# Four one-hot matrices of a summing step: three on VectorE, the fourth on GpSimd

## The diff under test

The one-hot buffer's first three matrices are made by VectorE in one operation of 128x384; the fourth is made by GpSimd, which adds the tile's first node to the row 0 to 127 and compares it with the rows' nodes. GpSimd waits, as VectorE does, for the matmuls of two steps before; TensorE waits for both. GpSimd reads the tile's first node from a small buffer that ScalarE fills with one copy of one column per step, when the step's load has landed.

```diff
@@ -1605,10 +1605,12 @@
     onehot = wk.f32(2 * B4 * P).rearrange("p (r t n) -> p r t n", r=2, t=B4)
     ring = wk.f32(ROUND * B4 * SENT).rearrange("p (r t f) -> p r t f", r=ROUND, t=B4)
     sums = s.arena[0:F, 0:NTP * P]
-    names = ("onehot_ready", "part_ready", "added", "kept")
-    onehot_ready, part_ready, added, kept = (s.sem("sum_" + n) for n in names)
+    first = wk.f32(ROUND)
+    names = ("onehot_ready", "pool_ready", "taken", "part_ready", "added", "kept", "first_ready")
+    onehot_ready, pool_ready, taken, part_ready, added, kept, first_ready = (s.sem("sum_" + n) for n in names)
     landed = [s.sem(f"sum_landed{k}") for k in range(ROUND)]
     PART = 0
+    HERE = B4 - 1
     places = s.scattered.rearrange("(g p t) f -> p g (t f)", p=P, t=B4)
 
     def loads(base):
@@ -1634,11 +1636,23 @@
             for k in range(ROUND):
                 sp.wait_ge(landed[k], 16 * (PAIRS // ROUND))
 
+        @block.gpsimd
+        def _(pool):
+            def tick(base, b):
+                q = base + b
+                wait(pool, part_ready, q - 1)
+                pool.wait_ge(first_ready, q + 1)
+                pool.sem_inc(taken, 1)
+                nc.gpsimd.tensor_scalar(onehot[:, b % 2, HERE], s.iota_row[:, :], first[:, b:b + 1],
+                                        ring[:, b, HERE, TAG + 1:SENT], ALU.add, ALU.is_equal).then_inc(pool_ready, 1)
+            rounds(pool, tick, 0, total=PAIRS)
+
         @block.tensor
         def _(pe):
             def tick(base, b):
                 q = base + b
                 pe.wait_ge(onehot_ready, q + 1)
+                pe.wait_ge(pool_ready, q + 1)
                 wait(pe, added, q)
                 for i in range(B4):
                     m = nc.tensor.matmul(s.bank(PART + b % 2)[0:F, 0:P], ring[:, b, i, 0:F], onehot[:, b % 2, i, :],
@@ -1655,6 +1669,7 @@
                 act.load([at], s.pair_tile[0:1, bass.ds(q, 1)])
                 to = bass.ds(act.snap(at, min_val=0, max_val=(GROUPS_E - 1) * B4), B4)
                 act.wait_ge(landed[b], loads(base))
+                nc.scalar.copy(first[:, b:b + 1], s.pair_first[:, bass.ds(q, 1)]).then_inc(first_ready, 1)
                 wait(act, kept, q)
                 nc.scalar.copy(s.sorted_weight[:, to], ring[:, b, :, C])
                 nc.scalar.copy(s.sorted_dst[:, to], ring[:, b, :, TAG])
@@ -1674,9 +1689,9 @@
                 if live(base, b, 0, PAIRS):
                     wait(dve, part_ready, base + (b - 1))
                     dve.wait_ge(landed[b], loads(base))
-                    v.scalar_tensor_tensor(out=onehot[:, b % 2], in0=ring[:, b, :, TAG + 1:SENT].broadcast_to((P, B4, P)),
+                    v.scalar_tensor_tensor(out=onehot[:, b % 2, 0:HERE], in0=ring[:, b, 0:HERE, TAG + 1:SENT].broadcast_to((P, HERE, P)),
                                            scalar=s.pair_first[:, bass.ds(q, 1)],
-                                           in1=s.iota_row[:, :].unsqueeze(1).broadcast_to((P, B4, P)),
+                                           in1=s.iota_row[:, :].unsqueeze(1).broadcast_to((P, HERE, P)),
                                            op0=ALU.subtract, op1=ALU.is_equal).then_inc(onehot_ready, 1)
                 if isinstance(base, int) and base + b == 1:
                     v.memset(sums, 0.0).then_inc(added, 1)
```

## The program it belongs to

```python
row, col = (edge_index[0], edge_index[1])
alpha = jnp.concatenate([x[row], x[col]], axis=-1) @ weight
alpha = edge_attr[:, None] * alpha
sums = jax.ops.segment_sum(alpha, row, num_segments=num_node)
counts = jax.ops.segment_sum(jnp.ones((row.shape[0],)), row, num_segments=num_node)
out = sums / jnp.maximum(counts, 1.0)[:, None]
return out + bias
```

## The kernel as it stood

| | |
|---|---|
| time, median of 3 runs | 9653.89 us (9653.75 to 9654.64) |
| profiled execution, time and span | 9658.47 us, 9656.8 us |
| VectorE's one-hot operations (L1677) | 6925.4 to 7508.9 us, x488, median 751 ns |
| VectorE's adds (L1686) | x488, median 280 ns |
| ScalarE's copies in the pass (L1659) | 128x4, mean 197 ns |
| loads (L1631), issue to landing | 2.1 us median |

### Profiler output for the unedited kernel

How to read it: one execution, slowest core, us unless ns; L and a number is a source line. 1 busy time by engine, 2 the same in 40 slices (tenths; PEclk the granted TensorE clock), 3 DMA queues, 4 the chain that set the end, 5 groups by cost and what they waited for, 6 DMA issues and landing times. The chain is left out here.

```text
span 9656.8 us, 169875 instructions
## 1 busy us (share of the span) xinstructions
PE 5949.5 (62%) x30694; PEld 5069.5 (52%) x30695; DVE 5442.4 (56%) x16949; ACT 1787.8 (19%) x6630; POOL 6231.4 (65%) x6478
## 2 busy tenths in 40 slices
PE   4444444476999999998633333333388644444467
PEld 4444444445777777777533333333377644444455
DVE  6544444425777777777655555555488533333344
ACT  0000000012444444444200000000133110010011
POOL 7777777722777777772177777777400177777776
PEclk5555555556999999999755555555699555555555
DMA  5111111101222222221122121222244111111122
GB/s 145 26 27 27 27 27 27 41 8 49 53 54 53 53 53 53 54 53 34 36 52 53 52 53 53 52 52 52 60 119 119 30 27 27 27 27 27 27 31 33
DMA packets 568074, 452.79 MB, mean 47 GB/s; under 512 B 267251, under 2 KB 457508, under 8 KB 567365
## 3 DMA queue, kind: packets, MB, share of 16 engines
q0 software_dynamic: 208464, 223.84, 11.9%
q1 hardware_dynamic: 343409, 221.79, 9.7%
q10 hardware_dynamic: 16132, 6.40, 0.3%
HBM read 363.49 MB, written 86.42 MB: 47 GB/s over the span
## 5 line engine op out<-in xcount | busy, mean ns | idle before, releaser
L1735 POOL DMA_INDIRECT work<-x_saved,work x1564 | 1482.0, 948 | 1234.9 <-DMA work<-arena 758.5
L1517 POOL DMA_INDIRECT scattered<-work x1664 | 1639.1, 985 | 844.5 <-issue 506.2
L209 POOL DMA_INDIRECT work<-message_table,work x1664 | 1604.6, 964 | 826.2 <-issue 505.9
L421 POOL DMA_INDIRECT work<-in_x_dram,work x1564 | 1492.5, 954 | 487.5 <-issue 475.7
L1546 PE MATMUL psum<-X,work 128*128 x3328 | 817.1, 424 | 1338.0 <-DVE work L1584 1289.1
L1779 PE MATMUL psum<-work 128*128 x3904 | 939.6, 426 | 979.2 <-SPq L1754 901.1
L501 PE MATMUL psum<-work 128*128 x3904 | 934.4, 423 | 933.9 <-SPq L372 899.8
L1546 PEld LDWEIGHTS psum<-X,work 128*128 128x128 f32 x3328 | 740.8, 327 | 1414.4 <-issue 1414.4
L1779 PEld LDWEIGHTS psum<-work 128*128 128x128 f32 x3904 | 863.9, 328 | 1059.0 <-issue 1055.2
L501 PEld LDWEIGHTS psum<-work 128*128 128x128 f32 x3904 | 863.2, 328 | 1005.2 <-issue 1002.1
L1850 DVE TENSOR_SCALAR work<-work,arena 128x128 f32<-128x128 f32 x1952 | 549.9, 356 | 1114.4 <-PE psum L1779 968.2
(11 more groups left out here) (309 smaller groups left out, 8321.0 us busy)
## 6 DMA issues: line engine op xcount, KB each, us to landing
work<-scattered SPq DMA_DIRECT2D x488, 136.0 KB, 2.1
work<-reset_rows SPq DMA_DIRECT2D x416, 128.0 KB, 3.1
work<-rel_rows SPq DMA_DIRECT2D x416, 128.0 KB, 3.2
work<-message_table,work POOLq DMA_INDIRECT x1664
scattered<-work POOLq DMA_INDIRECT x1664, 2.3
work<-in_x_dram,work POOLq DMA_INDIRECT x1564, 2.5
work<-x_saved,work POOLq DMA_INDIRECT x1564, 2.5
edge_rows<-arena SPq DMA_DIRECT2D x1, 7488.0 KB
```

Of the source, the lines that this page charges most:

```text
L209: pool.indirect_dma_start(ring_rows(b % RING, i), None, table, bass.IndirectOffsetOnAxis(ap=slots[:, b, i:i + 1], axis=0)).then_inc(landed ...
L421: pool.indirect_dma_start(ring[:, b, i, 0:C], None, A["x"], bass.IndirectOffsetOnAxis(ap=at(i), axis=0)).then_inc(landed[b], 16)
L1517: pool.indirect_dma_start(s.scattered, bass.IndirectOffsetOnAxis(ap=at, axis=0), rows[:, b, i, :], None).then_inc(sent[b], 16)
L1735: pool.indirect_dma_start(ring[:, b, i, :], None, table, bass.IndirectOffsetOnAxis(ap=slots[:, b, i:i + 1], axis=0)).then_inc(landed[b], 16)
```

## Timing with the edit

| | before | after |
|---|---|---|
| time, median | 9653.82 us | 9715.84 us (9713.94 to 9717.93) |
| span of the profiled execution | 9656.8 us | 9714.0 us |
| VectorE's one-hot operation, median | 751 ns | 619 ns |
| GpSimd's one-hot operation, median | none | 1143 ns |

A forecast was written before the change was run, and what follows sets the result against it. It took the chain of matmuls, VectorE's matrices and the add of two steps before to bound the summing pass, with TensorE the nearest engine bound. Saving 244 x 0.134 = 33 us from 9,654 us, it predicted 9,624 us, range 9,602 to 9,690.

The forecast's parts named there:

- VectorE's shorter operation: Summing pass: 384 instead of 512 columns should take about 0.617 us, 0.134 us less, by 1.05 ns a column.
- stays inside 0.617 us plus the add: Summing pass: GpSimd's matrix, estimated from a 0.292 us operation, ends within VectorE's operation plus add (0.28 us), even with later wake-up.
- The way to the other side: Summing pass: VectorE and GpSimd take turns at SBUF, 0.158 us more per pair, 39 us, near 9,693 us; slower 0.31.
- The gain of 33 us: Summing pass: VectorE's operation, 0.134 us shorter, saves once per pair of steps on the chain, 244 x 0.134 = 33 us.
- ScalarE's copy is off the path: Summing pass: ScalarE's extra small copy runs when a load lands, steps ahead; no cost was counted.

## Review

### Why the prediction was wrong

The forecast was 9,624 us, faster by some 30 us, in a range of 9,602 to 9,690 us. The kernel took 9715.84 us, 62 us longer than before, and outside the range.

**The main cause.** A step's matrices wait for the matmuls of two steps before, and TensorE waits for the matrices. On this chain GpSimd's operation now stands behind VectorE's: the same matmuls release both, VectorE's starts first, and because it reads two SBUF tensors GpSimd's gets through only after VectorE's has ended. In the changed kernel GpSimd's took 1125 ns on the mean (1101 without one of 12.40 us at the start) and ended 0.66 to 0.67 us after VectorE's in 410 of 468 steps; with GpSimd making all four matrices and VectorE only adding, it took 791 ns. With one of VectorE's two operands moved to PSUM and nothing else of the pass changed, it took 791 ns again and the kernel 9642.61 us, 73 us less than the changed kernel. Taking the operation off the chain instead, by four buffers for the fourth matrix, gave 9642.67 us.

The Trainium skill ("SBUF — State Buffer", section "SBUF: two separate sides") says that GpSimd shares one pair of SBUF ports with VectorE, that an operation with two SBUF inputs takes it, and that whichever starts first keeps it for the whole instruction. The runs agree on the two inputs, and with VectorE first on the whole instruction too: with VectorE making all four matrices in 0.75 us and GpSimd a fifth that nobody reads, GpSimd's still ended 0.66 to 0.67 us after VectorE's. With GpSimd first the hold is shorter by the spans of the profile: behind a GpSimd operation of 0.79 us that started 0.09 us ahead, VectorE's took 0.76 us instead of 0.62, so it lost 0.14 us where waiting for GpSimd's end would have lost it 0.70.

**VectorE's shorter operation: right.** 384 columns were put at 0.617 us from two other widths; they took 0.618.

**GpSimd's operation "stays inside 0.617 us plus the add": the step that failed.** It was sized at 0.292 us from the one GpSimd operation over 128x128 in the trace, which selects by position and takes no per-partition numbers. The new one, a comparison of numbers, takes 0.79 us with nothing in its way. That alone would not have cost the 62 us: with one of VectorE's operands in PSUM the kernel, at 0.791 us, was no slower than before (ratio 0.9995, interval 0.9985 to 1.0004). What cost them is that VectorE's operation held it until its own end, which made it 1.10 us long.

**The way to the other side was the right one, and undersized.** It had GpSimd and VectorE take turns at SBUF, 0.617 + 0.292 us in place of 0.751: 0.158 us a pair of steps and 39 us in all. Measured: the pair went from 2.33 to 2.60 us, 0.27 us, and 244 pairs of that are 65 us. Two terms were off. After VectorE's 0.62 us came not 0.292 but 0.67 us of GpSimd, which by the same sum would be 0.54 us a pair, twice what was measured. But the 0.751 us was not all that it replaced: before the change the add followed the matrices, and TensorE waited for its end. These rows of the kernel before show it:

```profile
7201.78 0.75 DVE L1677 SCALAR_TENSOR_TENSOR work<-work,arena,iota_row 128x512 f32<-128x512 f32 x1 [0.44 <-PE psum L1644]
7202.45 0.28 DVE L1686 TENSOR_TENSOR arena<-psum,arena 66x128 f32 x1
...
7202.88 1.99 PE L1644 MATMUL psum<-work 128*66 128x128 f32 x16 [0.33 <-DVE arena L1686]
```

From the start of VectorE's operation to TensorE's restart it was 1.10 us; after the change it is 0.62 + 0.67 + 0.10 = 1.39 us, 1.37 on the mean of the pass, with the add hidden behind GpSimd. This way was given less weight than the gain, although the only reason against it was that no row showed the two engines at once; and the 9,693 us that it gave lay above the stated range's 9,690.

**The gain of 33 us: not to be had, even without GpSimd's cost.** The sum took TensorE and VectorE as the only limits and had no term for the loads. But SyncE needs 1.163 us of its own for each load: a register load of 267 ns, a DMA instruction of 346 ns, and register arithmetic and other instructions between them. The step before took 1.166 us, so only 0.3% was open in steady state. Three kernels that rid the chain of GpSimd's cost in different ways (GpSimd making 32 of its 128 columns, VectorE's operand in PSUM, four buffers) ended at 9642.6 to 9643.5 us, 7 to 8 us under the kernel before by the medians, which the intervals of their ratios (up to 1.0000, 1.0001 and 1.0004) do not set clear of no gain. They ran faster only until the loads that lay ready were used up: with the operand in PSUM TensorE got through 712 matmul instructions from 7000 to 7100 us, and 690 from 7300 to 7400, 1.16 us a step. With four buffers and one register load for eight steps the pace went to 1.130 us and the kernel to 9629.97 us, 21 us under the kernel before. The rest of the 33 us is not accounted for run by run; in that kernel VectorE's operation took 631 ns on the mean and not 618.

**ScalarE's copy is off the path: right** in the changed kernel, where GpSimd waited for it 15 times in 500 us, 6.3 us.

Before the change the chain set the step of 1.166 us, not yet SyncE's pace, though the two lie 0.003 us apart. From the 51st step to the last VectorE's operation started 4.3 to 4.8 us after ScalarE had begun to copy from the same load, so the load had long landed, and this margin did not shrink. With the operand in PSUM it fell to 0.1 to 0.4 us by the 151st step and stayed there. The kernel before was not run with faster loads alone.

### What to carry to other kernels

Before moving part of a VectorE operation to GpSimd, look at what VectorE reads meanwhile: a GpSimd operation that starts behind one of VectorE's with two SBUF tensors did not get through before that one had ended, and moving one of the two to PSUM, which here cost VectorE nothing (614 against 618 ns), took that away. A helper engine with a longer operation belongs off the chain: two more buffers for its matrix turned 62 us of loss into none. Before counting a gain on one chain, add up the instructions of the queue that issues the loads; a sequencer that shows no busy time can still have no time to spare.

### What the runs showed of the hardware that was not expected

A GpSimd comparison over 128x128 float32 with two per-partition numbers takes 0.79 us alone and steadily (780 to 806 ns over 1952 of them); over 32 columns 0.47 us at the least, so by estimate about 0.36 us of it goes by no column (0.47 - 32 x (0.79 - 0.47) / 96).

A VectorE operation with two SBUF tensors held a GpSimd operation even before it had started itself, while VectorE was still zeroing the sums. At the start of the pass in the changed kernel (timeline, GpSimd's row and VectorE's):

```profile
6922.04 12.40 POOL L1646 TENSOR_SCALAR work<-iota_row,work 128x128 f32<-128x128 f32 x1 [1.34 <-PE psum L1658]
```
```profile
6922.64 10.72 DVE L1697 MEMSET arena<- 66x12800 f32 x1 [2.61 <-issue]
6933.29 0.49 DVE L1692 SCALAR_TENSOR_TENSOR work<-work,arena,iota_row 128x384 f32<-128x384 f32 x1
```

The operation began 0.60 us ahead of the zeroing and ended at 6934.44, 0.66 us after the end of the one-hot operation that followed the zeroing, the same distance as in the steady stretch. The zeroing by itself does not hold GpSimd: with GpSimd making all four matrices and VectorE only adding, 12 GpSimd operations ran beside it at 0.78 to 0.81 us each. In the run with the operand in PSUM, where the one-hot operation behind the zeroing reads one SBUF tensor, the GpSimd operation began 0.68 us ahead of the zeroing and was done in 0.79 us. How long before its start VectorE's operation takes hold is not shown.
